# First attention scores of two heads side by side in the two 64-row halves of TensorE

## The chip, the cores and the metric

One core of one Trainium2 chip runs one program. The metric is the device time of one execution in microseconds; the kernel before has a median of 707.45 us over 3 runs (706.99 to 710.3).

## What is computed

The reference is one adaptive-layer-norm block over 8 batches of 512 tokens with 128 features. What matters here is the causal attention in it:

```python
Q = einsum('bsd,dhr,hre->bhse', x, q_U, q_V) + q_b      # 16 heads of 8 features
K = einsum('bhsr,hrd->bhsd', Pk, k_V) + k_b
scores = einsum('bhse,bhte->bhst', Q, K) * scale
scores = where(causal, scores, -1e9)
attn = softmax(scores, axis=-1)
ctx = einsum('bhst,bhtd->bhsd', attn, V)
```

After it come an output projection, a layer norm and a low-rank MLP, then a second adaptive norm and a routed mixture of 8 experts (two per token) beside a shared expert.

## The kernel before, in words

**Groups.** The 16 heads of a batch are worked in 4 groups of 4 (`GROUPS`, `JH`), so attention has 32 groups (`NG`). Queries and keys are kept as bf16 parts of three sizes; the six products of parts that count are stacked over the contraction: 6 x 8 = 48 rows (`SROWS`). Three more rows (`MROWS`) hold minus the row maximum as three bf16 parts, against ones in the key stack, which makes 51 (`QROWS`).

**Two scores.** Each group's scores are computed twice. *First scores* (`s1`, L1232) have the queries on the output partitions; VectorE takes each row's maximum from them (`take_max`, L1669). *Second scores* (`s2`, L1258) have the keys on the partitions and take the maximum off within the product; ScalarE writes their exponentials (L989), and `context` (L1280, matmuls at L1293) multiplies them with the values.

**First scores.** `S1_UNITS` lists 12 units per group: units 0 to 3 hold two heads each (query tiles 0 and 1, with 128 and 256 keys), units 4 to 11 one head each (query tiles 2 and 3, with 384 and 512 keys). A unit is one mask matmul of 128 rows (L1245: the identity times `later_q`, over the diagonal 128 keys of each head) and one product per head (L1248). The product contracts over all 128 rows: head j's query stack is in its own half of the partitions, the other half of `q_st[:, g, j]` is zero, and the key stack `k_st[:, g, j // 2]` holds two heads, one in each half. The zeros come from a zero plane in `q_d` (loaded with each query stack, L586), and from a fill by ScalarE at the start (L972).

**Second scores** already use the two halves as separate 64-row operands: masks from `lower_k`, `upper_k` and `ident_h` (L1272), products of 51 rows (L1276), the two halves into two different banks of `ps_s2`, four masks and the products of a unit in a row.

**Order of the work.** `step(n)` of every engine is written out by hand. Step n of TensorE does: s2(n) units 0 and 1; the first key tile of context(n-1); s1(n+3) units 0 and 1; in some steps the output projection O; s1 units 2 and 3; s2 units 2 and 3; the other key tiles of context(n-1); the transpose M of the split maximum (L1254); s1 units 4 and 5; in some steps the transpose T of the input (L1209), the projections K (L1223) and V (L1229); s1 units 6 and 7; in some steps the projection Q (L1223); s2 units 4 and 5; s1 units 8 to 11; in some steps the transpose U (L1216). Every fourth step has the same extras: O and K where n mod 4 is 0, V where it is 1, U and the loads of sums where it is 2, T and Q where it is 3. O begins at n = 8; K, T and Q end at n = 20; V ends at n = 25.

**Ring of banks.** S1 units, M, O, T, K, V, Q and U share three banks of `ps_r` in turn (`ring_order`, `bank` at L1173). `bank` makes TensorE wait until the tile three places before it in that order has been read: by VectorE for S1 units and O, by ScalarE for the others.

**Other queues.** SyncE (`load_stack`, L570) issues for each group two loads of query rows (L586) and two of key rows (L589); behind them stand the load of the sums (L623), the stores and loads of the maximum (L597, L607). VectorE does the maxima and between them the layer norms, the reciprocals (L1692) and the addition of O (L1685).

## Time and profile before

| | before |
|---|---|
| median of 3 runs | 707.45 us (706.99 to 710.3) |
| profiled execution, its own time | 709.68 us |
| its span, first to last instruction | 707.9 us |
| mean granted TensorE clock | 0.977 of 2.4 GHz |
| TensorE matmul, busy | 633.5 us |
| VectorE, busy | 449.8 us |
| ScalarE, busy | 409.1 us |
| GpSimd, busy | 301.6 us |

The profiled execution's own time is 1.8 us above its span; sums over pieces of the trace are sums within the span. In the rows, PE is TensorE's matmuls, DVE is VectorE, ACT is ScalarE, SPq is SyncE's queue, ps_r is the ring of banks and ps_s the four banks of the second scores. In a timeline each row is one piece: when it starts, how long it is (a matmul's own duration holds its way through the array, so two matmuls in a row overlap; what one costs is read from start to start), the engine, the line, what is written from what, how often; and in brackets how long the engine was idle before it and which instruction ended that.

### The profile page before, as it was taken

To read this page: it belongs to the slowest core of one execution; us is meant where nothing else is said; L and a number is where in the kernel's file an instruction comes from. 1 tells how busy PE (TensorE), PEld (TensorE's weight loads), DVE (VectorE), ACT (ScalarE), POOL (GpSimd) and SP (SyncE) were. 2 spreads that over 40 slices of the span, in tenths; PEclk is the share of its full clock that TensorE was granted. 3 is DMA by queue.
4 is the path that set the end of the run, shared out by engine and by line. 5 is a ranking of instruction groups with operands and counts; after the bars stand their busy time and mean duration, and the time that the engine had idled before them with its cause. 6 is when DMAs were issued, how large, how long until landed. Compare 5 with 4: busy or idle time off the path is not lost.

```text
span 707.9 us, 15411 instructions
## 1 busy us (share of the span) xinstructions
PE 633.5 (89%) x5358; PEld 418.8 (59%) x5389; DVE 449.8 (64%) x1346; ACT 409.1 (58%) x720; POOL 301.6 (43%) x480
## 2 busy tenths in 40 slices
PE   4977899998999989999978886999897999999997
PEld 3543444444444544444434665766766999999993
DVE  5759887879888776767742878777672222222227
ACT  4432667675676767656666465676433555555550
POOL 4232424243442524232313438766671454454452
PEclk9999999999999999999989998999899999999999
DMA  9552332443343344332462511211236677777879
GB/s 211 188 176 74 117 100 88 140 139 119 109 145 100 127 139 129 135 107 73 136 185 102 141 40 52 80 51 50 69 96 197 196 216 228 229 216 236 232 219 318
DMA packets 86125, 100.97 MB, mean 143 GB/s; under 512 B 13008, under 2 KB 68216, under 8 KB 85952
## 3 DMA queue, kind: packets, MB, share of 16 engines
q1 hardware_dynamic: 76896, 87.19, 40.5%
q0 software_dynamic: 4544, 9.45, 3.7%
q10 hardware_dynamic: 4608, 3.35, 1.8%
q8 instruction: 43, 0.70, 0.4%
q14 instruction: 34, 0.28, 0.1%
HBM read 60.28 MB, written 37.57 MB: 138 GB/s over the span
## 4 chain that ended last, share of the span: by engine, by line
PE 54%; DVE 13%; DMA 9%; ACT 7%; SPq 6%; issue 5%; POOL 5%; POOLq 0%; ACTq 0%; DVEq 0%
PE ps_pv L1293 9%; PE ps_r L1478 8%; PE ps_s L1468 7%; PE ps_r L1248 5%; DVE row_max L1669 5%; PE ps_r L1245 4%; PE ps_pv L1364 4%; DMA arena<-slots_d 4%; PE ps_s L1276 3%; POOL slots_d L910 3%; PE ps_r L1223 2%; PE ps_s L1372 2%; PE ps_s L1272 2%; ACT arena L1081 2%; DMA k_d<-arena_early 1%
## 5 line engine op out<-in xcount | busy, mean ns | idle before, releaser
L1669 DVE TENSOR_REDUCE row_max<-ps_r 128x1 f32<-128x384 f32 (+3 forms) x384 | 207.0, 595 | 62.4 <-PE ps_r L1248 56.4
L989 ACT ACTIVATE arena<-ps_s 128x1024 f32<-128x1024 f32 (+1 forms) x192 | 159.3, 881 | 73.1 <-PE ps_s L1276 72.4
L1245 PE MATMUL ps_r<-later_q,ident_b 128*128 128x128 bf16 (+1 forms) x384 | 91.8, 245 | 24.5 <-DVE row_max L1669 17.5
L956 POOL DMA_INDIRECT y_d<-arena,target x78 | 74.8, 959 | 88.8 <-DVE arena L1878 76.6
L1248 PE MATMUL ps_r<-arena 128*128 128x128 bf16 (+3 forms) x481 | 110.6, 299 | 0.0
L1245 PEld LDWEIGHTS ps_r<-later_q,ident_b 128*128 128x128 bf16 x384 | 36.0, 97 | 84.5 <-DVE row_max L1669 43.2
L1874 DVE TENSOR_TENSOR arena<-ps_r,arena_early 128x256 f32<-128x256 f32 x39 | 16.6, 425 | 106.9 <-PE ps_r L1478 106.9
L1293 PE MATMUL ps_pv<-arena 128*32 128x512 f32 (+3 forms) x1024 | 83.9, 446 | 0.1
L910 POOL DMA_INDIRECT slots_d<-arena,slots x64 | 65.5, 1023 | 18.2 <-issue 18.2
L1276 PE MATMUL ps_s<-arena 51*128 51x256 bf16 (+3 forms) x512 | 60.2, 300 | 0.0
L1478 PEld LDWEIGHTS ps_r<-arena 128*128 128x128 f32 x480 | 58.2, 192 | 1.5
L1248 PEld LDWEIGHTS ps_r<-arena 128*128 128x128 bf16 x512 | 50.9, 100 | 13.0 <-issue 2.5
L1478 PE MATMUL ps_r<-arena 128*128 128x128 f32 x480 | 58.3, 275 | 0.0
L1144 ACT ACTIVATE arena<-ps_s,arena 128x256 f32<-128x256 f32 x120 | 50.4, 471 | 13.5 <-PE ps_s L1468 12.8
L1468 PE MATMUL ps_s<-arena 128*128 128x256 f32 x240 | 56.8, 379 | 0.0
L831 POOL TENSOR_SCALAR neg_part<-row_max 128x16 bf16<-128x16 f32 x32 | 8.3, 259 | 90.4 <-DVE row_max L1669 90.4
L1293 PEld LDWEIGHTS ps_pv<-arena 128*32 128x32 f32 x1024 | 27.0, 110 | 32.4 <-issue 26.1
L1468 PEld LDWEIGHTS ps_s<-arena 128*128 128x128 f32 x240 | 43.3, 190 | 4.6
L1272 PE MATMUL ps_s<-ident_h,lower_k 64*128 64x64 bf16 (+1 forms) x384 | 40.0, 205 | 5.0 <-ACT arena L989 4.6
L1102 ACT ACTIVATE arena<-ps_s,cols 128x512 f32<-128x512 f32 x32 | 21.6, 686 | 31.6 <-PE ps_s L1372 30.9
L770 POOL TENSOR_TENSOR var_eps<-moments,ln_eps 128x4 f32<-128x4 f32 x24 | 4.9, 202 | 80.2 <-DVE moments L1494 80.2
L1272 PE MATMUL ps_s<-ident_h,upper_k 64*128 64x64 bf16 (+1 forms) x384 | 38.8, 198 | 0.0
(236 smaller groups left out, 1133.9 us busy)
## 6 DMA issues: line engine op xcount, KB each, us to landing
arena<-in_ew SPq DMA_DIRECT2D x30, 514.0 KB
ctx_d<-ctx_raw SPq DMA_DIRECT2D x32, 256.0 KB, 3.3
arena<-q_d SPq DMA_DIRECT2D x64, 102.0 KB
arena<-k_d SPq DMA_DIRECT2D x64, 96.0 KB
arena<-slots_d SPq DMA_DIRECT2D x39, 132.0 KB, 3.3
arena_early<-in_ew SPq DMA_DIRECT2D x9, 514.0 KB
arena<-y_d SPq DMA_DIRECT2D x8, 512.0 KB, 6.5
q_d<-arena_early SPq DMA_DIRECT2D x8, 384.0 KB, 2.8
```

The lines of the kernel that those rows point to most:

```text
L910: pool.indirect_dma_start(slots_d[:], bass.IndirectOffsetOnAxis(ap=slots[:, c, i:i + 1], axis=0), n3x[:, c, i, :], None).then_inc(scattere ...
L956: pool.indirect_dma_start(y_d[:], bass.IndirectOffsetOnAxis(ap=target[:, k, c:c + 1], axis=0), res[:, k, c, :], None).then_inc(put[k], 16)
L989: act.activation(dst, src, ACT.Exp, scale=SCALE).then_inc(exp_done, 1)
L1144: act.activation(x_hidden[:, k, f], ps_s2[:, 2 * (k % 2) + f // 2, (f % 2) * SLOTS:(f % 2 + 1) * SLOTS], ACT.Relu, bias=x_w[k][:, FF + NF ...
L1245: pe.matmul(diag, ident_b[:], later_q[:].unsqueeze(1).to_broadcast([P, len(js), P]), start=True, stop=False, skip_group_check=True)
L1248: mm = pe.matmul(bnk[:, k * keys:(k + 1) * keys], q_st[b % 2][:, g, j, i * P:(i + 1) * P], k_st[b % 2][:, g, j // 2, 0:keys], start=False, ...
L1272: pe.matmul(banks[half][:, :, at:at + HALF], stationary[whole], near, start=(at == 0), stop=False, skip_group_check=True)
L1276: mm = pe.matmul(banks[j % 2][:, k // 2, :], k_st[b % 2][rows, g, j // 2, kt * P:(kt + 1) * P], q_st[b % 2][rows, g, j, kt * P:S], start=F ...
L1293: mm = pe.matmul(ps_pv[32 * j:32 * j + 32, kt * P:S], v_sb[b % 2][:, kt, GROUPS * j + g, :], probs[:, p % 2, at:at + length], start=(kt == ...
L1468: mm = pe.matmul(ps_s2[:, 2 * (k % 2) + f // 2, (f % 2) * SLOTS:(f % 2 + 1) * SLOTS], x_w[k][:, f * P:(f + 1) * P], tok_t[:, k], start=Tru ...
L1478: mm = pe.matmul(ps_s1[:, k % 2, c * P:(c + 1) * P], x_hidden[:, k, f, c * P:(c + 1) * P], x_w[k][:, FF + f * D:FF + (f + 1) * D], start=( ...
L1669: dve.reduce_max(row_max[:, m % 2, js[0] % 2, j:j + len(js), i], src, AXIS.X).then_inc(max_taken, 1)
```

## The change

First scores are computed for a pair of units at a time. Units u and u+1 always hold heads of opposite halves; both banks are taken first, then four mask matmuls of 64 rows (two stationaries by two halves, each 64 keys wide per head), then the products of the two halves alternating, each over the 48 rows of its own half. The query stacks lose their zero padding (`q_st` has 2 heads side by side in place of 4), so the zero plane in `q_d`, its two DMAs, its rows in the loads and the fill by ScalarE go. The masks for it are slices of two wider tensors. `take_max`, the ring's order and the second scores' arithmetic are as before. `first.at` is moved on so that all that is behind `q_st` keeps its place.

```diff
-        q_st = [first.take(GROUPS, JH, S, dt=BF16) for k in range(2)]
+        q_st = [first.take(GROUPS, 2, S, dt=BF16) for k in range(2)]
+        first.at += GROUPS * 2 * S
-        q_d = dram("q_d", (2, len(PRODUCTS) + 1, P, S), BF16)
+        q_d = dram("q_d", (2, len(PRODUCTS), P, S), BF16)
...
-            later_q = sb("later_q", [P, P], BF16, until=front)
             ident_h = sb("ident_h", [P, HALF], BF16, until=front)
-            lower_k = sb("lower_k", [P, P], BF16, until=front)
-            upper_k = sb("upper_k", [P, P], BF16, until=front)
+            later_q = sb("later_q", [P, HALF + P], BF16, until=front)
+            later_k = sb("later_k", [P, HALF + P], BF16, until=front)
+            lower_q, upper_q = later_q[:, HALF:HALF + P], later_q[:, 0:P]
+            lower_k, upper_k = later_k[:, HALF:HALF + P], later_k[:, 0:P]
...
-                    sp.wait_ge(v_zeroed, 1)
-                    for k in range(2):
-                        sp.dma_start(q_d[k, len(PRODUCTS)].rearrange("p (c s) -> p c s", c=2),
-                                     zeros[:].bitcast(BF16).unsqueeze(1).to_broadcast([P, 2, S // 2])).then_inc(zero_rows, 16)
...
                         if b < 2:
                             wait(sp, k_ones, b + 1)
-                            wait(sp, q_zeroed, b + 1)
-                            wait(sp, zero_rows, 32)
...
-                                sp.dma_start(q_st[b % 2][HALF * half:HALF * half + QROWS, g, half:JH:2], q_rows[0:QROWS, heads, :])\
+                                sp.dma_start(q_st[b % 2][HALF * half:HALF * half + SROWS, g], q_rows[0:SROWS, heads, :])\
                                     .then_inc(st_loaded[g], 16)
...
-                            sp.dma_start(q_st[b % 2][row:row + MROWS, g, half:JH:2], src[:, half]).then_inc(max_loaded[m % 2], 16)
+                            sp.dma_start(q_st[b % 2][row:row + MROWS, g], src[:, half]).then_inc(max_loaded[m % 2], 16)
...
-                    for stack in q_st:
-                        act.activation(stack[:].rearrange("p g j s -> p (g j s)").bitcast(F32), zeros[:, 0:1].to_broadcast([P, GROUPS * JH * S // 2]), ACT.Copy)\
-                            .then_inc(q_zeroed, 1)
...
-                        for u in units:
+                        for u in units[::2]:
                             i, js = S1_UNITS[u]
-                            n = NS1 * m + u
+                            keys = P * (i + 1)
                             if u == 0:
                                 pe.wait_ge(st_loaded[g], 64 * (b + 1))
-                            bnk = bank("S", n)
-                            keys = P * (i + 1)
-                            diag = bnk[:, 0:len(js) * keys].rearrange("p (j s) -> p j s", j=len(js))[:, :, keys - P:keys]
-                            pe.matmul(diag, ident_b[:], later_q[:].unsqueeze(1).to_broadcast([P, len(js), P]), start=True, stop=False,
-                                      skip_group_check=True)
+                            banks = [bank("S", NS1 * m + u + half)[:, 0:len(js) * keys].rearrange("p (j s) -> p j s", s=keys) for half in range(2)]
+                            for stationary, at in ((lower_q, keys - P), (upper_q, keys - HALF)):
+                                for half in range(2):
+                                    whole = slice(HALF * half, HALF * half + HALF)
+                                    near = ident_h[whole].unsqueeze(1).to_broadcast([HALF, len(js), HALF])
+                                    pe.matmul(banks[half][:, :, at:at + HALF], stationary[whole], near, start=(at == keys - P), stop=False,
+                                              skip_group_check=True)
                             for k, j in enumerate(js):
-                                mm = pe.matmul(bnk[:, k * keys:(k + 1) * keys], q_st[b % 2][:, g, j, i * P:(i + 1) * P],
-                                               k_st[b % 2][:, g, j // 2, 0:keys], start=False, stop=True, skip_group_check=True)
-                            mm.then_inc(s1_done, 1)
+                                for half in range(2):
+                                    rows = slice(HALF * half, HALF * half + SROWS)
+                                    mm = pe.matmul(banks[half][:, k, :], q_st[b % 2][rows, g, j // 2, i * P:(i + 1) * P],
+                                                   k_st[b % 2][rows, g, j // 2, 0:keys], start=False, stop=True, skip_group_check=True)
+                                    if k == len(js) - 1:
+                                        mm.then_inc(s1_done, 1)
```

GpSimd builds the mask tensors at the start with one memset and one selection fewer, on 192 columns in place of 128.

## Rows read from the trace of the kernel before

**Rows 1.** The page: busy time, share of the span, instructions of each engine.

```profile
PE 633.5 (89%) x5358; PEld 418.8 (59%) x5389; DVE 449.8 (64%) x1346; ACT 409.1 (58%) x720; POOL 301.6 (43%) x480
```

**Rows 2.** Stretch, busy us of PE, PEld, DVE, ACT, POOL, clock, DMA share, GB/s.

```profile
60.00:80.00 20.00, 14.54 (x125) 6.82 (x128) 18.06 (x41) 11.15 (x17) 7.49 (x17) 1.00 0.28 94
79.00:384.00 305.00, 280.52 (x3214) 140.99 (x3235) 225.47 (x547) 205.08 (x295) 102.93 (x218) 0.99 0.37 122
```

**Rows 3.** Waits of VectorE, in total, times, longest.

```profile
DVE row_max L1669 <- PE ps_r L1248: 56.4, 80, 1.8
```

**Rows 4.** Timeline of TensorE, step 18 and the end of step 17.

```profile
250.52 0.23 PE L1245 MATMUL ps_r<-later_q,ident_b 128*128 128x128 bf16 x1 [0.69 <-DVE row_max L1669]
...
250.90 0.20 PE L1272 MATMUL ps_s<-ident_h,lower_k 64*128 64x64 bf16 x2
...
251.18 0.19 PE L1272 MATMUL ps_s<-ident_h,lower_k 64*128 64x64 bf16 x2
...
252.55 0.28 PE L1245 MATMUL ps_r<-later_q,ident_b 128*128 128x256 bf16 x1
...
253.47 0.28 PE L1245 MATMUL ps_r<-later_q,ident_b 128*128 128x256 bf16 x1
...
253.90 0.20 PE L1272 MATMUL ps_s<-ident_h,lower_k 64*128 64x64 bf16 x2
...
254.14 0.19 PE L1272 MATMUL ps_s<-ident_h,lower_k 64*128 64x64 bf16 x2
...
256.06 0.23 PE L1245 MATMUL ps_r<-later_q,ident_b 128*128 128x128 bf16 x1
...
256.28 0.22 PE L1245 MATMUL ps_r<-later_q,ident_b 128*128 128x128 bf16 x1
...
257.10 0.23 PE L1245 MATMUL ps_r<-later_q,ident_b 128*128 128x128 bf16 x1 [0.21 <-DVE row_max L1669]
...
257.42 0.23 PE L1272 MATMUL ps_s<-ident_h,lower_k 64*128 64x128 bf16 x2
...
257.77 0.22 PE L1272 MATMUL ps_s<-ident_h,lower_k 64*128 64x128 bf16 x2
```

**Rows 5.** Timeline of VectorE, step 18.

```profile
252.99 1.95 DVE L1669 TENSOR_REDUCE row_max<-ps_r 128x2 f32<-128x256 f32 x4 [0.73 <-PE ps_r L1248]
...
256.49 1.95 DVE L1669 TENSOR_REDUCE row_max<-ps_r 128x1 f32<-128x384 f32 x4 [1.04 <-PE ps_r L1248]
...
258.86 1.88 DVE L1669 TENSOR_REDUCE row_max<-ps_r 128x1 f32<-128x512 f32 x3
```

**Rows 6.** Timeline of TensorE, step 20, with O and K.

```profile
274.13 1.11 PE L1303 MATMUL ps_r<-w_out,ctx_n 128*128 128x128 f32 x8
275.08 0.27 PE L1245 MATMUL ps_r<-later_q,ident_b 128*128 128x256 bf16 x1
...
275.40 0.27 PE L1245 MATMUL ps_r<-later_q,ident_b 128*128 128x256 bf16 x1
...
275.83 0.20 PE L1272 MATMUL ps_s<-ident_h,lower_k 64*128 64x64 bf16 x2
...
277.81 0.24 PE L1254 MATMUL ps_r<-ident_b,neg_part 128*48 128x128 bf16 x1
```

**Rows 7.** Timeline of VectorE, step 20: reading O.

```profile
276.81 0.68 DVE L1685 TENSOR_TENSOR h_sb<-ps_r,h_sb 128x512 f32<-128x512 f32 x1
```

**Rows 8.** Timeline of TensorE, step 19: the Q projection.

```profile
268.44 1.10 PE L1223 MATMUL ps_r<-arena_early,w_qkv 128*128 128x512 f32 x2 [0.20 <-ACT arena_early L996]
```

**Rows 9.** Timeline of SyncE's queue: one query and one key load.

```profile
255.35 0.72 SPq L586 DMA_DIRECT2D arena<-q_d  x1
256.12 0.57 SPq L589 DMA_DIRECT2D arena<-k_d  x1
```

**Rows 10.** Chain that ended last, at the start of the kernel.

```profile
1.71 8.06 DMA arena<-in_w_mod
```

**Rows 11.** Timeline of ScalarE: its first work after the fill.

```profile
21.63 0.78 ACT L996 ACTIVATE arena_early<-ps_r,cols 128x512 f32<-128x512 f32 x1 [8.51 <-PE ps_r L1209]
```

32 lines of the change are left out of this document (15 added, 17 removed).

## The prediction

> **What bounds the kernel now.** Read first the page's busy times: TensorE is busy for 89% of the span and no other engine above 64% [rows 1]. That says "TensorE", but it is an average over two stages. So next the busy time by stretch: in the attention stage, 79 to 384 us, TensorE is busy for 280.5 of 305 us, VectorE for 225.5, ScalarE for 205.1 [rows 2]. A kernel bound by TensorE alone would show nobody waiting on the way; here VectorE's row maxima wait 56.4 us for first scores [rows 3], and TensorE waits for row maxima too, 0.69 us in the first of rows 4. The two take turns, and only a timeline of one step tells who ends each turn. Read step 18, VectorE beside TensorE. VectorE reads units 8 to 11 without a pause (1.88 us for three, 258.86 to 260.74) [rows 5], and unit 11 can start only when unit 8's bank is read: that is the 0.69 us wait. Then TensorE works alone (second scores, context, units 0 and 1) while VectorE runs dry: 0.73 us idle before unit 0, 1.04 us before unit 4 [rows 5]. So the loop is: unit 8 read, unit 11, s2 units 0 and 1, context, unit 0, unit 0 read, unit 3 (it needs unit 0's bank), s2, context, M, unit 4, the readings of units 4 to 8. First scores are on this loop only at four places; the others lie beside VectorE's readings.
>
> **What the change takes from TensorE.** The second scores already have the new form, so their rows price it. A pair with 512 keys (four masks of 64 rows, two products side by side) takes 250.90 to 251.18, 0.28 us; with 384 keys 253.90 to 254.14, 0.24; with 2 x 256 keys 257.42 to 257.77, 0.35 [rows 4]. A pair with 2 x 128 keys isn't shown alone; I take 0.24 (0.35 less 256 columns at the 128 columns per 0.05 us by which 0.24 and 0.28 differ; bounds 0.24 and 0.35). The old form costs 0.22 per unit with 384 keys (256.06 to 256.28) [rows 4] and 0.32 per unit with 2 x 256 keys (275.08 to 275.40) [rows 6]; for 512 and 2 x 128 keys I estimate 0.27 and 0.23 by the same 0.05. A step's first scores fall from 2x0.23 + 2x0.32 + 4x0.22 + 4x0.27 = 3.06 us to 0.24 + 0.35 + 2x0.24 + 2x0.28 = 1.63.
>
> A second saving is the turn from 128-row to 64-row work. Unit 3 starts at 253.47 and the next s2 mask at 253.90, 0.43 us, where the unit itself costs 0.32 [rows 4, 6]: some 0.1 us to change over. After the change first and second scores both have 64 rows and follow each other without it, at four places in a plain step; I take 0.09 each. Together TensorE sheds 1.43 + 0.36 = 1.8 us per step, 52 us over the 29 steps (0 to 28) that hold both kinds.
>
> The Trainium skill's "TensorEngine Tiling (Array Packing)" speaks for a large gain under "Theoretical Speedup" (up to 2x for a contraction of 64 or less) and against it under "PSUM Bottleneck" (tiling speeds up the matmuls and not the reading of PSUM). By the first alone the sum would be the 52 us, by the second nothing. The rows side with the second, though not wholly; both are rivals below.
>
> **What of it reaches the end: a plain step.** Step 18, from the same reading of unit 8. TensorE's s2 comes 0.09 sooner (no change over), so units 0 and 1 start at 252.46. Unit 0 is read from 0.44 us after its start (252.99 less 252.55), so from 252.90, and takes 0.43 (an estimate for 256 of 512 columns, from 1.95 for units 0 to 3) [rows 4, 5]. The pair (2, 3) needs unit 0's bank, as unit 3 does now: it starts at 253.38, and s2 follows at 253.73 in place of 253.90. Gain 0.17. Context and M pass it on: unit 4 starts at 255.89 and is read from 256.32 (the 0.43 of 256.06 to 256.49). Now the pairing costs: unit 6 doesn't wait for unit 4 today, only unit 7 does (257.10, with 0.21 us idle) [rows 4]. The pair (6, 7) waits for it: 256.32 + 0.55 + 0.06 = 256.93, readable at 257.36, while VectorE would have taken unit 6 at 256.32 + 2x0.47 = 257.26. The pause of 0.10 gives a part back: **gain 0.08**. TensorE's other 1.7 us become waiting. In a step with V (7 of the steps) the pair (6, 7) waits in the same way for the reading of unit 5 and the whole gain is gone: 0.
>
> **Steps with more on TensorE.** Step 20 holds O and K. Now O starts at 274.13, units 2 and 3 at 275.08 and s2 at 275.83 [rows 6]: 0.75 us of TensorE with nothing to wait for, since units 0 and 1 are read beside O. The pair costs 0.35, and no change over follows: 0.40 saved here. Of it some 0.1 is lost because M must wait until O is read (L1685 [rows 7] starts once unit 3 is read, and M needs that bank), then the pair (4, 5) before K and no change over after the pair (6, 7) give 0.2 back: **gain 0.5** in the four steps 8, 12, 16, 20. Step 4 has K alone: 0.25, and step 0 the same; steps 24 and 28 have O alone: 0.3 each. Steps with T and Q (3, 7, 11, 15, 19): T and then Q are waited for through ScalarE (268.44, idle 0.20) [rows 8]; the pairs ahead of them bring them 0.25 sooner, and their reading releases the next units and exponentials: **0.25** each. Steps 23 and 27, plain: 0.1.
>
> Sum: 4x0.5 + 2x0.25 + 2x0.3 + 5x0.25 + 2x0.1 + 7x0.08 (n mod 4 = 2) + 7x0 = 5.1 us.
>
> **Loads.** A query load is issued in 0.72 us, a key load, which has the form that the query load gets (48 rows, one stretch per row), in 0.57 [rows 9]: 0.15 less, 64 times. SyncE is mostly ahead; it counts once in the first groups, where four query loads stand ahead of the first store of a maximum: 0.6 us. I keep the sums' load at nothing; it is covered by slack except in three or four steps, worth up to 0.3 each.
>
> **The start.** ScalarE's fill goes, but ScalarE then idles 8.51 us [rows 11]: nothing. The two zero DMAs (256 KB) stand behind the w_mod load that bounds the start (8.06 us) [rows 10]; as they are issued behind it, 0, at most 1 us if they share its engines: I take 0.1. GpSimd's masks have no waiter: 0.
>
> Total 5.1 + 0.6 + 0.1 = 5.8 us. Against the profiled execution, span 707.9 becomes 702.1 and its own time 709.68 becomes 703.9. That execution was 2.2 us above the median, so the median of 707.45 goes to 701.6. The stage behind attention is not touched and starts 5.8 us sooner.
>
> **Rivals.**
> (a) *All gains are eaten* (no change within 0.5%, which is 3.5 us, about what a measurement of this kernel can tell from none). VectorE's reading with its pauses bounds each step, the pauses for pairs cost 0.1 more in each than I worked out: 29x0.1 = 2.9 us, gain 2.9, 704.5. For it: VectorE has 225 us of work in 305 [rows 2] and I found one kind of step with no gain. Against: the O and K steps, where nothing of VectorE's is near. Chance 0.25. The PSUM bottleneck of the Trainium skill's "TensorEngine Tiling (Array Packing)" would be this in its strict form.
> (b) *More comes through*: each change over (0.36 per step) is on the path: 29x0.36 = 10.4 us, 697.0. For it: they are on TensorE between VectorE's waits. Against: the pair waits sit behind them. Chance 0.12. That all 52 us come through (655) has 0.01, since VectorE's readings and waits stand in the loop. The 2x rule of the same page of the Trainium skill would be that.
> (c) *Slower: pairs starve VectorE.* A pair's two banks come only when both halves are done, and starting it takes two free banks of three. While VectorE reads one unit of 512 columns (0.60 us from start to start, 1.88 for three [rows 5]) the next pair must be released and become readable: 0.06 (unit 4, read from 256.49 for 0.55, lets unit 7 start at 257.10) plus 0.48 (0.43 for 384 columns and 0.05 for 128 more) [rows 4, 5], 0.54 in all. It decides if a pair takes 0.06 us longer than the second scores' rows say. If the halves ran one after the other (+0.21), units 10/11, 2/3, 4/5 and 6/7 would each add 0.15 to 0.2 to the loop: 0.7 x 29 = 20 us against 5.8: 721.5. A milder form, with the load of the sums late at the end of every fourth step (the pair (0, 1) then needs unit 11 read, one of its units doesn't now), costs 0.3 x 8 = 2.4 and stays in (a). Against: the second scores overlap with these shapes. Chance 0.05.
> (d) *The clock falls* because TensorE idles more. It would be busy some 7.5 of 10 us; at 60 to 80 us it is busy 14.54 of 20 with a granted clock of 1.00 [rows 2]. 2% of the stage at 1.2 GHz would cost 3 us: 704.6, in (a).
>
> **How the numbers follow.** The forecast has 0.57, (a) 0.25, (b) 0.13 with its extreme, (c) 0.05. Predicted 701.6. The range takes in (b) at 697.0 and (a) up to 706.0: 697.0 to 706.0. Faster by over 0.5% (below 703.9): most of the forecast's and (b)'s chance and little of (a), 0.66. Same 0.28, slower 0.06.
>
> **What would show it.** Right: L1248's matmuls start in twos, within 0.01 us of each other; TensorE's busy time in attention drops by 35 to 55 us, while the waits for row maxima grow by nearly as much; step 18's length is within 0.1 us of before, and a step with O and K is 0.4 to 0.6 shorter; VectorE has a new pause before unit 6; L586 takes 0.57 us. Wrong: plain steps shorter by 0.3 or more (b), pauses of VectorE inside units 8 to 11 (c), or a clock below 0.99 between 79 and 384 us (d).

## The result, and the profile after

The changed kernel takes 746.24 us (median of 10 runs, 739.72 to 752.8) where the kernel before takes 709.39 (10 runs on the same chip, 705.65 to 711.45): a ratio of 1.0504, with a 95% interval of 1.0463 to 1.0546. The forecast was 701.6, so even its sign was wrong. The profiled execution took 742.52 us by its own time, with a span of 740.8, 32.9 us above that of before.

First the page: the busy times that answer to [rows 1], and the clock in 40 slices. In the clock's line a 9 is nine tenths or more of full speed, a 5 is half.

```profile
PE 616.9 (83%) x5773; PEld 406.9 (55%) x5773; DVE 456.0 (62%) x1346; ACT 402.2 (54%) x718; POOL 301.1 (41%) x478
...
PEclk9975588999798798999798999899999999999999
```

The same line of the kernel before:

```profile
PEclk9999999999999999999989998999899999999999
```

TensorE's busy time fell by only 16.6 us, where its matmuls were to shed some 50. The reason is in the second line: slices 3 to 22 (37 to 407 us) hold the first scores of the start and nearly all of attention, and eleven of these twenty are below nine tenths; before it was one. (The first two digits say nothing: the trace's clock record begins only at 42.3 us, 47.9 before, and a Q projection at 22.50 us takes 2.06 us, where one at 70.03 us, at half clock, takes 2.05.) The busy time by stretch shows what that means (columns as in [rows 2]: stretch, its length, busy us of PE, PEld, DVE, ACT, POOL, clock, DMA share, GB/s). The first two rows answer to [rows 2].

```profile
60.00:80.00 20.00, 13.49 (x109) 6.19 (x108) 14.85 (x36) 6.43 (x10) 4.79 (x14) 0.50 0.15 43
79.00:384.00 305.00, 241.77 (x3239) 120.46 (x3237) 225.27 (x531) 186.31 (x271) 97.98 (x204) 0.89 0.32 103
...
45.80:83.30 37.50, 24.15 (x197) 11.43 (x197) 26.69 (x64) 9.66 (x16) 9.07 (x22) 0.50 0.32 99
...
182.30:185.70 3.40, 3.40 (x26) 0.88 (x25) 1.67 (x3) 1.94 (x2) 1.65 (x6) 0.50 0.38 108
192.50:202.80 10.30, 8.74 (x74) 3.65 (x78) 6.42 (x12) 4.40 (x6) 4.87 (x10) 0.50 0.26 79
```

The granted clock is 0.50, which is 1.2 of 2.4 GHz, in one long stretch at the start (45.8 to 83.3 us) and again and again in the stage: 0.89 on the mean of 305 us is 0.11 x 305 x 2 = 67 us at half clock, against 6 before.

Where do the 32.9 us of the span lie? The matmuls of the context are a good ruler, since both kernels have 1024 of them, with the first at the end of the start and the last at the end of attention (median and extremes in ns, then the start of the first and of the last, in us). Before:

```profile
L1293 PE MATMUL ps_pv<-arena x1024: 272/486/1061, 78.7 to 383.6; 128*32 128x512 f32 x43, 128*32 128x256 f32 x43, 128*32 128x128 f32 x43, 128*32 128x384 f32 x42
```

And after:

```profile
L1289 PE MATMUL ps_pv<-arena x1024: 272/486/1062, 86.7 to 419.0; 128*32 128x512 f32 x43, 128*32 128x256 f32 x43, 128*32 128x128 f32 x43, 128*32 128x384 f32 x42
```

The start is longer by 8.0 us, the stage by 27.4 (332.3 in place of 304.9), and what lies behind it is shorter by 2.5. So two things are to be explained, and the clock is a suspect for both. Inside the stage the granted clock also tells where to compare step with step: five steps from the 4th context to the 9th run at full clock in both kernels. After:

```profile
123.40:173.09 49.69, 39.50 (x593) 20.44 (x592) 40.02 (x98) 35.38 (x53) 19.85 (x40) 1.00 0.37 118
```

The same five steps before:

```profile
108.27:157.87 49.60, 46.97 (x529) 23.37 (x532) 39.28 (x98) 35.50 (x53) 19.85 (x40) 1.00 0.37 121
```

TensorE has 7.47 us less to do in five steps, 1.5 per step (1.8 were forecast), VectorE nearly the same (0.7 us more), and the five steps take 0.09 us *longer*. At full clock the change gives nothing and costs nothing. The waits say where the freed time of TensorE went (waiting engine and line, releaser, total, times, longest). They answer to [rows 3].

```profile
DVE row_max L1665 <- PE ps_r L1243: 92.8, 121, 3.0
...
PE ps_r L1238 <- DVE row_max L1665: 71.1, 99, 2.2
```

The second of them in the kernel before:

```profile
PE ps_r L1245 <- DVE row_max L1669: 17.5, 42, 1.7
```

VectorE waits 92.8 us for first scores in place of 56.4, and TensorE waits 71.1 us for row maxima in place of 17.5. Both wait more for each other.

Step by step the stage falls into two parts. Take the 31 stretches from the first matmul of one context to the first of the next. Twelve of them have no half clock in either kernel, and they are 0.01 us longer than before on the mean (none by more than 0.2 either way). The other 19 are 1.44 us longer on the mean, 27.3 us together: all that the stage has lost.

The pairs themselves are as forecast. A timeline of TensorE in steps 16 and 17, where pairs of the sizes of [rows 4] and the O of [rows 6] can be read from start to start:

```profile
259.14 1.16 PE L1299 MATMUL ps_r<-w_out,ctx_n 128*128 128x128 f32 x8
260.23 0.29 PE L1238 MATMUL ps_r<-ident_h,later_q 64*128 64x128 bf16 x4
260.35 0.38 PE L1243 MATMUL ps_r<-arena 48*128 48x256 bf16 x4
260.57 0.22 PE L1268 MATMUL ps_s<-ident_h,later_k 64*128 64x64 bf16 x4
...
264.55 0.23 PE L1238 MATMUL ps_r<-ident_h,later_q 64*128 64x64 bf16 x4
264.61 0.34 PE L1243 MATMUL ps_r<-arena 48*128 48x384 bf16 x2
264.77 0.29 PE L1268 MATMUL ps_s<-ident_h,later_k 64*128 64x128 bf16 x4
...
267.25 0.23 PE L1238 MATMUL ps_r<-ident_h,later_q 64*128 64x64 bf16 x4 [0.87 <-DVE row_max L1665]
267.30 0.40 PE L1243 MATMUL ps_r<-arena 48*128 48x512 bf16 x2
267.52 0.24 PE L1268 MATMUL ps_s<-ident_h,later_k 64*128 64x64 bf16 x4
```

A pair with 2 x 256 keys takes 0.34 us (forecast 0.35), with 384 keys 0.22 (0.24), with 512 keys 0.27 (0.28). What is not as forecast is the release. The last pair starts at 267.25 (weights, mask) when unit 8 has been read. By the trace's event times that reading ends at 267.101: 0.145 us lie between, where the kernel before needs 0.055 (reading ends 259.547, matmul at 259.604). Between the two, the trace after has a semaphore wait as an instruction of its own, at 267.140: `bank` is called twice, and two waits do not fit on one matmul. 109 of the 192 pairs have two waits for row maxima, with such an instruction ahead of the weights. The time is the same all through: 100 pairs that TensorE stood waiting for start 0.145 to 0.147 us behind the reading; before, such a unit mostly starts 0.055 to 0.057 behind it.

### The profile page after: what moved, and what is told of

Its sections match the earlier page's. It is cut to its first block, busy times and chain, and to the rows that moved or that the text cites. A ratio compares the mean times of both kernels' runs of the same rounds, so it can differ in the third digit from the quotient of the medians.

```text
span 740.8 us, 16355 instructions
## 1 busy us (share of the span) xinstructions
PE 616.9 (83%) x5773; PEld 406.9 (55%) x5773; DVE 456.0 (62%) x1346; ACT 402.2 (54%) x718; POOL 301.1 (41%) x478
## 4 chain that ended last, share of the span: by engine, by line
PE 52%; DVE 17%; DMA 8%; ACT 7%; issue 6%; SPq 5%; POOL 5%; ACTq 0%; POOLq 0%; DVEq 0%
PE ps_pv L1289 9%; DVE row_max L1665 9%; PE ps_r L1474 7%; PE ps_s L1464 7%; PE ps_r L1238 4%; PE ps_r L1243 4%; PE ps_pv L1360 3%; PE ps_s L1272 3%; POOL slots_d L904 3%; DMA arena<-slots_d 2%; PE ps_r L1214 2%; PE ps_s L1368 2%; ACT arena L1072 2%; DMA arena<-y_d 2%; PE ps_s L1268 1%
## 5 line engine op out<-in xcount | busy, mean ns | idle before, releaser
L1665 DVE TENSOR_REDUCE row_max<-ps_r 128x1 f32<-128x384 f32 (+3 forms) x384 | 213.3, 596 | 95.0 <-PE ps_r L1243 92.8
L1238 PE MATMUL ps_r<-ident_h,later_q 64*128 64x64 bf16 (+1 forms) x768 | 51.5, 212 | 76.5 <-DVE row_max L1665 71.1
L1238 PEld LDWEIGHTS ps_r<-ident_h,later_q 64*128 64x128 bf16 x768 | 26.2, 96 | 144.7 <-DVE row_max L1665 73.6
L1289 PE MATMUL ps_pv<-arena 128*32 128x512 f32 (+3 forms) x1024 | 97.2, 503 | 0.1
L1870 DVE TENSOR_TENSOR arena<-ps_r,arena_early 128x256 f32<-128x256 f32 x39 | 16.6, 425 | 107.4 <-PE ps_r L1474 107.4
L1243 PE MATMUL ps_r<-arena 48*128 48x384 bf16 (+3 forms) x512 | 76.6, 331 | 0.0
L1272 PE MATMUL ps_s<-arena 51*128 51x256 bf16 (+3 forms) x512 | 68.7, 327 | 0.0
L1268 PE MATMUL ps_s<-ident_h,later_k 64*128 64x64 bf16 (+1 forms) x768 | 51.9, 209 | 4.2 <-ACT arena L980 3.8
L1268 PEld LDWEIGHTS ps_s<-ident_h,later_k 64*128 64x128 bf16 x768 | 39.8, 101 | 28.2 <-issue 12.3
L1289 PEld LDWEIGHTS ps_pv<-arena 128*32 128x32 f32 x1024 | 28.7, 118 | 39.1 <-issue 31.4
L766 POOL TENSOR_TENSOR var_eps<-moments,ln_eps 128x4 f32<-128x4 f32 x24 | 4.9, 203 | 92.8 <-DVE moments L1490 92.8
L1093 ACT ACTIVATE arena<-ps_s,cols 128x512 f32<-128x512 f32 x32 | 21.7, 686 | 31.5 <-PE ps_s L1368 30.8
L1360 PE MATMUL ps_pv<-w_fc,arena 128*128 128x128 f32 x256 | 33.8, 296 | 1.6 <-ACT arena L1072 1.6
```

Source lines behind the costliest of these rows:

```text
L1238: pe.matmul(banks[half][:, :, at:at + HALF], stationary[whole], near, start=(at == keys - P), stop=False, skip_group_check=True)
L1243: mm = pe.matmul(banks[half][:, k, :], q_st[b % 2][rows, g, j // 2, i * P:(i + 1) * P], k_st[b % 2][rows, g, j // 2, 0:keys], start=False, ...
L1268: pe.matmul(banks[half][:, :, at:at + HALF], stationary[whole], near, start=(at == 0), stop=False, skip_group_check=True)
L1272: mm = pe.matmul(banks[j % 2][:, k // 2, :], k_st[b % 2][rows, g, j // 2, kt * P:(kt + 1) * P], q_st[b % 2][rows, g, j // 2, kt * P:S], st ...
L1289: mm = pe.matmul(ps_pv[32 * j:32 * j + 32, kt * P:S], v_sb[b % 2][:, kt, GROUPS * j + g, :], probs[:, p % 2, at:at + length], start=(kt == ...
L1360: mm = pe.matmul(ps_pv[:, i * P:(i + 1) * P], hidden[:, k, i * P:(i + 1) * P], w_fc2[:, k, :], start=(k == 0), stop=(k == NF - 1))
```

## The experiments

Eleven kernels were run. Their measurements share a ruler, so one table serves all. "First" is the start of the first context's matmul, "stage" the time from there to the start of the last one, "half" what of the stage the trace's clock record has at 1.2 GHz, "five steps" the stretch from the 4th context to the 9th, at clock 1.00 in every kernel. All are of the profiled execution, in us, which can lie some us from the median: e5's took 713.30 us by its own time (median 718.60), e3's 728.55 (724.23) and e11's 715.38 (709.74), the last two the slowest of their kernels, and e3's is outside its ratio. The ratio is against the kernel before, timed on the same chip; the chips differ from kernel to kernel, so two kernels are best compared by their ratios.

| kernel | first | stage | half | five steps | ratio (95%) |
|---|---|---|---|---|---|
| before | 78.7 | 304.9 | 7 | 49.60 | |
| after | 86.7 | 332.3 | 72 | 49.69 | 1.0504 (1.0463 to 1.0546) |
| e1: one wait per pair | 86.6 | 324.8 | 62 | 48.95 | 1.0372 (1.0332 to 1.0412) |
| e2: after, with fill | 86.8 | 314.3 | 10 | 49.97 | 1.0221 (1.0188 to 1.0255) |
| e3: unit by unit, 64 rows | 83.6 | 320.1 | 49 | 48.67 | 1.0184 (1.0116 to 1.0253) |
| e4: before, with the pairs' waits | 84.3 | 326.6 | 5 | 54.30 | 1.0396 (1.0363 to 1.0430) |
| e5: one wait, fill | 82.9 | 308.9 | 6 | 49.96 | 1.0169 (1.0108 to 1.0231) |
| e6: unit by unit, fill | 101.1 | 302.3 | 7 | 49.05 | 1.0260 (1.0201 to 1.0319) |
| e8: e2 with fill of 64 rows | 90.7 | 315.7 | 21 | 50.28 | 1.0301 (1.0254 to 1.0347) |
| e9: unit by unit, fill elsewhere | 94.8 | 301.9 | 1 | 49.87 | 1.0228 (1.0190 to 1.0266) |
| e10: one wait, fill elsewhere | 82.8 | 309.2 | 10 | 50.24 | 1.0149 (1.0100 to 1.0199) |
| e11: before, with e9's fill | 79.7 | 306.0 | 0 | 50.24 | 1.0031 (0.9997 to 1.0065) |
| e12: e10's start, e9's stage | 83.9 | 304.1 | 3 | 50.20 | 1.0066 (1.0037 to 1.0095) |

### e1: one wait per pair

VectorE reads in order, so where both of the tiles that a pair waits for are units, the wait for the later one is enough.

```diff
-                    def bank(name, k):
+                    def bank(name, k, also=None):
                         at = PLACE[name, k]
+                        if also is not None:
+                            later = PLACE["S", also] - 3
+                            if at >= 3 and RING[at - 3][0] == "S" and RING[later][0] == "S":
+                                return ring(name, k)
...
-                            banks = [bank("S", NS1 * m + u + half)[:, 0:len(js) * keys].rearrange("p (j s) -> p j s", s=keys) for half in range(2)]
+                            banks = [bank("S", NS1 * m + u + half, NS1 * m + u + 1 if half == 0 else None)[:, 0:len(js) * keys].rearrange("p (j s) -> p j s", s=keys) for half in range(2)]
```

> The changed kernel, but where both banks of a pair were last read by VectorE, TensorE waits once, for the later of the two, in place of twice. In the changed kernel the wait that stands by itself and the one on the weight load follow each other: the first mask matmul starts 0.145 us after the reading that frees the pair, against 0.055 before. Theory W (the pairs' waits are the loss): of some three such releases per step on the loop, each 0.06 us shorter, 29 steps: 5 us faster than the changed kernel, some 741. Theory C (the clock is the loss, 0.5 of full for a fifth of the attention stage): at best the same 5 us, mean granted clock in attention stays below 0.93, and the time stays above 735.

Measured: 735.76 us, 10.5 below the change as it was (9 by the ratios), twice the 5 us that either theory gave it. The five steps at full clock fall from 49.69 to 48.95, 0.15 us per step, which over 31 steps is 4.6 us. The stage fell by 7.5; the other 2.9 go with 10 us less at half clock. The second wait instruction is real, but most of the loss is still there, and so is the half clock.

### e2: work of no use in the idle time

Two matmuls of 128 rows and 512 columns go into the pair's first bank (the masks clear it afterwards), ahead of pairs (2, 3), (6, 7) and (10, 11), once that bank is free and while the second is waited for.

```diff
-                            banks = [bank("S", NS1 * m + u + half)[:, 0:len(js) * keys].rearrange("p (j s) -> p j s", s=keys) for half in range(2)]
+                            banks = []
+                            for half in range(2):
+                                banks.append(bank("S", NS1 * m + u + half)[:, 0:len(js) * keys].rearrange("p (j s) -> p j s", s=keys))
+                                if half == 0 and u in (2, 6, 10):
+                                    for extra in range(2):
+                                        pe.matmul(ring("S", NS1 * m + u), ident_b[:], k_st[b % 2][:, g, 0, :], start=True, stop=True, skip_group_check=True)
```

> The changed kernel with two idle-time matmuls (identity by a key stack, 512 columns, 128 rows) into the first bank of the pairs (2,3), (6,7) and (10,11), after that bank is free and before the wait for the second; the masks clear the bank behind them, so the scores are the same. They add TensorE work of 0.43 us three times a step, nearly all in time in which it waits. Theory C: the granted clock in attention goes back from 0.89 to 0.97 or more and the time falls from 746 to 712 to 722. Theory W: the clock may go up, but the time stays within 5 us of 746 or gets longer.

Measured: 724.79 us, 3 us above the range of the theory of the clock and far from the other's. A kernel that does strictly more on TensorE than the changed one is 21.5 us faster (20 by the ratios). The time at half clock in the stage fell from 72 to 10 us and the stage by 18.0, although the five steps at full clock are 0.28 us longer with the fill. This shows that the clock is the larger part of the loss in the stage. The start did not change (86.8): the fill there came at only three pairs of six. But its clock was at 0.50 only until 73.2 us, and not until 83.3, and that brought the first context no sooner.

### e3 and e4: the row form and the pairing, one without the other

e3 keeps the 64-row masks and 48-row products but takes bank after bank, as the kernel before. e4 keeps the 128-row form of the kernel before and takes the two banks of a pair together. First e3, against the change:

```diff
-                            banks = [bank("S", NS1 * m + u + half)[:, 0:len(js) * keys].rearrange("p (j s) -> p j s", s=keys) for half in range(2)]
-                            for stationary, at in ((lower_q, keys - P), (upper_q, keys - HALF)):
-                                for half in range(2):
...
+                            for half in range(2):
+                                into = bank("S", NS1 * m + u + half)[:, 0:len(js) * keys].rearrange("p (j s) -> p j s", s=keys)
...
+                                for stationary, at in ((lower_q, keys - P), (upper_q, keys - HALF)):
...
+                                for k, j in enumerate(js):
...
+                                mm.then_inc(s1_done, 1)
```

And e4, against the kernel before:

```diff
-                            bnk = bank("S", n)
+                            bnk = bank("S", n) if u % 2 == 0 else ring("S", n)
+                            if u % 2 == 0:
+                                bank("S", n + 1)
```

> The changed kernel with 64-row masks and 48-row products, but unit by unit: bank of unit u, its two masks and products, then bank of unit u+1 and its. It undoes the pairs' waits and the alternating order, and keeps the 64-row form and the smaller query stacks. Theory W: the loss goes, some 700 to 707. Theory C: TensorE has again nearly the work of before where the halves don't overlap, so the clock is at 0.95 or more and the time 700 to 712; if the halves overlap across units, the clock stays low (below 0.93) and the time is 720 to 740. The last would speak for C and against W.

> The kernel before with only the pairs' waits: ahead of each even unit TensorE waits for the banks of units u and u+1, the matmuls are those of before (128 rows, one unit after the other). So unit u moves behind the wait at three places of a plain step (0.32 + 0.22 + 0.27 = 0.8 us) and each release is 0.06 later. Theory W: 1.0 us per step, 29 steps, 735 to 740 at a clock near 0.97. Theory C: TensorE's work is that of before over a step 10% longer; if that is enough for the clock to fall, it shows below 0.93 and the time is 745 or more; otherwise as W says, and then the loss of the changed kernel, whose waits cost less than these, isn't explained by them.

Measured: 724.23 us for e3 (715.67 to 728.55) and 735.59 for e4. Each part alone loses, and in a different way. The whole stage of e3:

```profile
83.60:403.70 320.10, 280.79 (x3578) 140.40 (x3577) 228.00 (x547) 204.94 (x294) 103.24 (x217) 0.92 0.35 115
```

And of e4:

```profile
84.30:410.90 326.60, 278.93 (x3215) 142.93 (x3241) 233.76 (x546) 204.69 (x294) 103.09 (x217) 0.99 0.34 114
```

e3 has a clock of 0.92, but its five steps at full clock take 48.67 us, 0.93 *less* than before: 0.19 per step. e4 has a clock of 0.99 and loses 21.7 us of stage all the same, nearly all with its clock full, by its waits (some 3 us are the stretching of VectorE's work told of at the end). Read the two lines against each other: TensorE is busy for 279 of 327 us (85%) in e4 and for 281 of 320 (88%) in e3, and it is the busier one that loses the clock. At half clock a matmul lasts longer, which adds to e3's busy time; but in the five steps at full clock it is the same, 46.81 of 54.30 us (86%) in e4 and 43.27 of 48.67 (89%) in e3. What differs is the row form of the first scores, with what belongs to it (smaller query stacks, no fill by ScalarE).

### e5, e6, e8: fill at the start, fill by unit, fill of 64 rows

e5 is e1 with e2's fill, and fill ahead of every pair in the first three groups. e6 is e3 with one fill matmul ahead of units 9 and 10, and of every unit in the first three groups. e8 is e2 with 64 rows in the fill matmuls in place of 128. In e5:

```diff
...
+                            fills = 2 if m < LAG or u in (2, 6, 10) else 0
...
+                                for extra in range(fills if half == 0 else 0):
+                                    pe.matmul(ring("S", NS1 * m + u), ident_b[:], k_st[b % 2][:, g, 0, :], start=True, stop=True, skip_group_check=True)
```

In e6, against e3:

```diff
+                                if m < LAG or u + half in (9, 10):
+                                    pe.matmul(ring("S", NS1 * m + u + half), ident_b[:], k_st[b % 2][:, g, 0, :], start=True, stop=True, skip_group_check=True)
```

And in e8, against e2:

```diff
-                                        pe.matmul(ring("S", NS1 * m + u), ident_b[:], k_st[b % 2][:, g, 0, :], start=True, stop=True, skip_group_check=True)
+                                        pe.matmul(ring("S", NS1 * m + u), ident_b[0:HALF], k_st[b % 2][0:HALF, g, 0, :], start=True, stop=True, skip_group_check=True)
```

> The changed kernel with both cures together: the 128-row idle-time matmuls of the earlier run at pairs (2,3), (6,7), (10,11) and, in the three groups that are scored before the second scores begin, at every pair; and one wait for two at the other pairs. Clock and waits as separate losses: the waits' saving at the unfilled pairs is a few us, the start's clock comes back (5 to 8 us at the first context): 712 to 718. If instead the start's 8 us is the pairs' waits and not the clock, the first context stays at 86 us and the time at 721 or more.

> The unit-by-unit 64-row form (no pairs' waits) with one idle-time matmul of 128 rows and 512 columns ahead of units 9 and 10, and ahead of every unit in the first three groups. Clock theory: the granted clock returns to 0.97 or more and the time to 700 to 709, the first context to 80 us or sooner. If something else in the 64-row form costs the time, it stays at 715 or more with the clock back.

> As the earlier run with idle-time matmuls, but each of 64 rows in place of 128: the same columns and the same TensorE time. In the last runs 255 us of TensorE busy time in 300 went with a granted clock of 0.99 where first scores used 128 rows, and 265 in 300 with 0.92 where they used 48. If the rows at work count for the clock, this one is worse than the run with 128 rows: clock in attention 0.90 to 0.95, time 728 to 742. If only busy time counts: the same as with 128 rows, 0.97 or more and 722 to 727.

Measured: 718.60, 726.04 and 729.97 us. In e5, of the 27.4 us that the stage had lost 4.0 are left. That isn't the sum of e1 and e2 (27.6 us below the change, where theirs are 10.5 and 21.5): the pairs with fill still have both waits, and e5's five steps are those of e2 (49.96 and 49.97). It has the clock of e2 and an earlier start. e6 has the clock and the units' form in the stage, and its 302.3 us are 2.6 *less* than before; but its start is ruined: 101.1 us, where e3 had 83.6. The fill there, 512 columns ahead of every unit and itself at half clock, standing in the way of the first scores would explain it, and the 256 columns of e9 below cost less, but a run with the start alone changed is missing. The kernel was expected at 700 to 709 us. e8 is to tell rows from columns: the fill has the same columns at the same places, only half the rows, and in its trace it buys less. The stage has 21 us at half clock where e2 has 10, the start is 3.9 us longer, and the kernel is 5 us slower than e2; the two intervals only touch. The evidence is weaker than it looks: the trace is of one of e8's two slower executions (732.10 us, mean clock 0.932), and of the two faster ones (727.8) one has a mean of 0.983, above all four of e2 (0.955 to 0.971). The stage's clock of 0.97 is above the 0.90 to 0.95 that was expected, too.

### e9, e10, e11: the same fill in the context's bank

The fill now goes into the context's bank, once what stood there has been read, and ahead of the wait for a free bank of the ring: in the first three groups 256 columns ahead of every unit (e10: 512 per pair), later three times 512 columns around units 10 and 11. e9 is e3 with it, e10 is e1 with it. e11 is the control, the kernel *before* with e9's fill.

```diff
+                    def fill(m, u):
+                        start, steady = {u: 1 for u in range(NS1)}, {10: 1, 11: 2}
+                        times, columns = (start.get(u, 0), 256) if m < LAG else (steady.get(u, 0), 512)
+                        if times and m >= LAG:
+                            wait(pe, ctx_out, m - LAG)
+                        b, g = divmod(m, GROUPS)
+                        for k in range(times):
+                            pe.matmul(ps_pv[:, 0:columns], ident_b[:], k_st[b % 2][:, g, 0, 0:columns], start=True, stop=True, skip_group_check=True)
```

> The unit-by-unit 64-row form (no pairs' waits) with idle-time matmuls of 128 rows into the context's bank, which is free at that time: one of 512 columns ahead of the wait for unit 10's bank and two ahead of unit 11's, and in the first three groups one of 256 columns ahead of every unit. The earlier filled form took 299.0 us from its first to its last context (before: 301.6) and lost 0.1 us at each of two readings per step to filling that stood in the way, but 22 us at the start. Clock theory: start near 82 us in place of 101, 293 to 298 us between the contexts, time 700 to 709, a tie with the kernel before or slightly faster. If the 64-row form has a loss of its own beside the clock, 712 or more at a granted clock of 0.97 or more.

> The pairs as in the changed kernel, one wait for two, with the same filling as the unit-by-unit kernel beside it (two ahead of each pair at the start, three of 512 columns ahead of the pair (10,11)). The difference of the two is what waiting for two banks costs at full clock. My blind reckoning gave the pairs' waits 0.1 us in a plain step over what they hide, 3 us in all: then 703 to 712. If the pairs' waits are worse (each pair's first reading also comes later), 8 us or more over the other: 710 to 720.

> Control: the kernel before with the same filling as the unit-by-unit kernel. Its clock is 0.99 in attention already, so within 3 us of 708 if filling in idle time is free and the clock is all that it does; the start at half clock may end a little sooner (706). If it is slower by 5 us or more, filling has a price of its own, and the other kernels' filled times hold it too.

Measured: 723.70, 717.77 and 709.74 us. e11 is the kernel before, within the error: the fill does not pay there, and doesn't hurt. Its five steps are 0.64 us longer than before, so this fill costs 0.13 us per step, some 4 us over the stage. Its stage is only 1.1 us longer, for its last steps run at full clock where the kernel before has 7 us at half.

e9 and e10 are above the ranges that the theory of the clock gave them (700 to 709 and 703 to 712). e10 was to show by its distance from e9 what the pairs' waits cost at full clock: its five steps are 0.37 us longer, 2.3 us over the stage, but by its ratio it is the faster of the two, since its start is 12 us shorter.

e9 against e11 is the cleanest pair of all: the same units, order and fill, and only the row form (with its smaller query stacks) differs. In the stage, with nearly all of it at full clock in both, e9 wins: 301.9 against 306.0 us (some 3 of these 4.1 us are VectorE's stretching again), 0.37 in the five steps. At the start it loses 15 us. (The two traces are not alike: e9's is of its fastest execution, 721.30 us, e11's of its slowest, 715.38, which is 5 us longer behind attention.) Two stretches of e9, and its five steps:

```profile
48.00:58.00 10.00, 10.00 (x47) 4.51 (x46) 5.89 (x15) 0.60 (x1) 0.93 (x4) 0.50 0.52 162
60.00:90.00 30.00, 29.37 (x161) 11.68 (x161) 18.66 (x42) 7.79 (x13) 5.89 (x14) 0.50 0.13 38
124.97:174.84 49.87, 47.07 (x607) 22.67 (x607) 39.30 (x99) 35.57 (x53) 20.05 (x40) 1.00 0.37 117
```

The same of e11:

```profile
48.00:58.00 10.00, 8.13 (x52) 4.14 (x50) 9.07 (x23) 0.87 (x2) 1.48 (x6) 0.88 0.39 133
60.00:90.00 30.00, 25.43 (x250) 13.10 (x248) 25.59 (x62) 16.77 (x25) 10.75 (x24) 1.00 0.29 95
109.55:159.79 50.24, 49.24 (x548) 24.90 (x546) 39.56 (x99) 35.42 (x53) 20.05 (x40) 1.00 0.36 120
```

e9's TensorE is busy for 10.00 of 10 us, then for 29.37 of 30, and the clock stays at 0.50. e11's is busy for 25.43 of 30 and has 1.00. The Trainium skill's "TensorE: Matmul & The Clock Gate", Part 1, has the clock follow how busy TensorE has been. These rows don't agree with it if busy means time with a matmul under way; the measurement decides. (One caution: at half clock each matmul lasts twice as long, so 10.00 us of busy time is less work than it looks, 161 matmuls in 30 us against 250, so the second row alone could be an effect of the fallen clock.)

That the fallen clock costs the time is not shown here as it is in the stage. The mean clock of e9's six executions is 0.939, 0.940, 0.952, 0.953, 0.987 and 0.989, and all six took 721.3 to 724.3 us. Of the changed kernel, an execution with 0.953 took 739.72 us and one with 0.912 took 739.97. As the clock record of these traces begins only at 25 to 48 us, a mean can be too high; how far that explains it, no trace tells. So what the clock costs is read here from the steps of the traces, and not from the means.

### e12: the parts that were best

e10's pairs with fill in the first three groups, e9's units with fill from then on.

> Pairs with one wait and fill in the first three groups (as in the run with one wait and fill in the context bank), units alone with fill in the context bank afterwards. My theory (the clock of the start, and the pair's wait for two banks, are what the change loses beside the half clock): first context near 83 us, the 31 steps behind it some 298 us at a granted clock of 0.96 to 0.99, the rest as before (327 us): 708 us, 705 to 713, within 1% of the kernel before. Rival (the start's half clock lasts into the stage as it did with units and fill): first context at 90 us or later, 712 to 716 us.

Measured: 714.25 us, ratio 1.0066 (1.0037 to 1.0095), 1.3 us above the range that my theory gave it. The stage is 304.1 us, 0.8 below the kernel before, and the start 5.2 above it; the stretch from 47.8 to 71.6 us is at clock 0.50:

```profile
47.80:71.60 23.80, 19.71 (x125) 6.97 (x124) 16.95 (x44) 2.05 (x5) 3.65 (x13) 0.50 0.35 104
```

No version of the change beat the kernel before. At full clock, what the row form gains in the steps (e3: 48.67 against 49.60) the fill that keeps the clock takes back (e9: 49.87, e12: 50.20); and what e12 still loses lies in the start.

## Why the prediction was wrong

**What failed first: rival (d), "the clock falls because TensorE idles more", at 3 us.** The price was a guess of 2% of the stage at 1.2 GHz. It was 72 us of 332, or 22%. The argument that made it small was that the kernel before has 14.54 busy us of 20 at a clock of 1.00 between 60 and 80 us [rows 2]. That row is of a kernel whose first scores have 128 rows, and it says nothing of one where they have 64: the same 20 us after the change have 13.49 busy us, nearly as many, and a clock of 0.50 (part of those busy us is the half clock itself: 109 matmuls in place of 125). With the clock full, the stage would be near 305.5 us (304.9 plus 6.2 times the 0.09 that five steps are longer); it is 332.3. So 27 us go with the fallen clock, 0.41 for each of the 65 us more at half clock; work that TensorE alone bounds would lose 0.5. e1 and e3, with 55 and 43 us more at half clock than before, stand 24 and 21 us above what their own five steps give in the same way: 0.43 and 0.49. Without the stretching of VectorE's work told of at the end, which these sums hold too (1.9, 0.7 and 3.9 us more of it than before), it is 0.38, 0.42 and 0.40. That the clock is the cause, and not only goes with it, rests on e2: more work, full clock, 18 us off the stage.

**The release of a bank, priced at 0.06.** It is 0.145 for a pair, because a pair waits for two banks with two instructions. e1 gives 0.15 us per step back. The priced pause ahead of unit 6 and the new one ahead of unit 2 are there: VectorE idles before the pairs (2, 3) and (6, 7) for 0.3 to 0.8 us. Rival (c), that pairs starve VectorE, named this mechanism, but looked for it inside units 8 to 11, and there VectorE reads on: 2.60 us for four units at 266.41. Its milder form is what the change has.

```profile
259.24 0.76 DVE L1665 TENSOR_REDUCE row_max<-ps_r 128x2 f32<-128x256 f32 x2 [1.00 <-PE ps_r L1243]
260.77 1.29 DVE L1665 TENSOR_REDUCE row_max<-ps_r 128x2 f32<-128x512 f32 x2 [0.77 <-PE ps_r L1243]
...
263.38 1.02 DVE L1665 TENSOR_REDUCE row_max<-ps_r 128x1 f32<-128x384 f32 x2
264.97 1.02 DVE L1665 TENSOR_REDUCE row_max<-ps_r 128x1 f32<-128x384 f32 x2 [0.56 <-PE ps_r L1243]
...
266.41 2.60 DVE L1665 TENSOR_REDUCE row_max<-ps_r 128x1 f32<-128x512 f32 x4
```

**The start, priced as a gain of 0.1 and 0.6 for the loads.** I costed what the change takes from it (the fill by ScalarE, two DMAs) and not what it does to it: the first three groups have no second scores and no context, so first scores are most of what TensorE has there. With 64 rows the clock falls, and with pairs TensorE and VectorE take strict turns (TensorE waits 0.58 and 1.04 us for a row maximum ahead of the pairs at 65.15 and 67.42 us). The Q projection of [rows 8] takes 2.05 us there in place of 1.10. The first context comes 8.0 us late. e5 and e10 (82.9 and 82.8) show that one wait and fill together give half of it back; where the other half goes was not separated. It isn't the clock alone: e4 has the rows of before and the pairs' waits, its trace has half clock for only 10 and 3 us between 45 and 83 us, and its first context still comes at 84.3, 5.6 late; e3, units without pairs and at 0.50 from 30.7 to 85.3 us, has 83.6; and e2, with 10 us less at half clock behind 45 us than the change, gains nothing there.

**The steady gain, 5.1 us over the stage, came near only for a kernel that isn't this one.** Without pairs and at full clock (e3) the five steps are 0.93 us shorter than before; by the prediction's own terms they should be 0.25 (step 4) + 0 + 0.08 + 0.25 + 0.5 (step 8) = 1.08. That the sums are near each other is in part luck: those terms have the pairs' pauses in them, which e3 hasn't, and step by step e3 gains 0.21, 0.11, 0.21, 0.14 and 0.26. With pairs and one wait (e1) the five steps gain 0.65; with two waits, as the change has it, nothing. The four steps with O, and K behind it (8, 12, 16, 20), all without half clock, are each 0.17 us shorter after the change, where 0.5 was forecast. What was sound is the finding that most of the 52 us of freed TensorE time becomes waiting. One size can be named: step 8's pair (2, 3) behind O. From O's start to the second scores are 1.43 us after (259.14 to 260.57) and were 1.70 (274.13 to 275.83) [rows 6]: 0.27 saved and not 0.40, since the change over from 128 to 64 rows now stands behind O, 1.09 us to the pair in place of 0.95.

**The rest.** The w_mod load takes 7.96 us in place of 8.06 [rows 10], the 0.1 of the forecast, though one load in one trace doesn't show that the two DMAs were the reason. ScalarE without its fill idles 16.44 us ahead of its first work in place of 8.51 [rows 11], and that work starts at 21.57 in place of 21.63 us: nothing is gained. The query load's issue (L582) takes 0.54 to 0.60 us where 0.57 was forecast:

```profile
277.00 0.54 SPq L582 DMA_DIRECT2D arena<-q_d  x1
277.59 0.60 SPq L585 DMA_DIRECT2D arena<-k_d  x1
```

Of the prediction's list of signs, the longer waits for maxima, the matmuls in twos (0.02 us apart where it had 0.01), the pause ahead of unit 6 and L586 came as foretold. The step with O and K that was to be 0.4 to 0.6 shorter is 0.17 shorter, and step 18, 5.4 us of it at half clock, is 2.3 us longer where 0.1 was the bound. "A clock below 0.99 between 79 and 384 us" stood there as what would make it wrong, and did. The Trainium skill's "PSUM Bottleneck" (in "TensorEngine Tiling (Array Packing)"), by which the steady gain would be nothing, is not borne out strictly: e3 gains 0.19 us per step. The 2x rule of the same page is far off, too.

## What to carry to other kernels

Before work is taken off TensorE, or its matmuls are given fewer rows, read the granted clock of the kernel as it stands and ask what holds it up: with half the rows in first scores, TensorE had a sixth less to do in a step here, and the kernel got 5% slower. Price a change of the clock by rows with matmuls of the *new* form, and where there are none, as a rival with tens of us on it. And where two tiles are taken together in place of one after the other, count the waits: two on one instruction become an instruction more, 0.09 us at each, on a loop in which two engines take turns.

## What the runs showed of the hardware

**The form of the matmuls goes with the clock.** e3 against e4, e9 against e11 and e8 against e2 each change the rows and hold the rest as fast as they can: 0.92 against 0.99 in the stage, 0.50 against 1.00 at the start, 21 us of half clock against 10 (the weakest of the three). How the chip counts is not shown by this.

**VectorE's operations on two tensors stretch beside GpSimd's.** In some steps the four pieces of the layer norm (L1508 or L1513, two tensors and a scalar) last over 3 us together and not 1.13. VectorE's timeline after the change:

```profile
201.44 3.18 DVE L1508 SCALAR_TENSOR_TENSOR arena_early<-x_sb,moments,arena_early 128x128 f32<-128x128 f32 x4
```

The four pieces alone (shortest, median and longest in ns, then the first and the last start):

```profile
L1508 DVE SCALAR_TENSOR_TENSOR arena_early<-x_sb,moments,arena_early x4: 340/848/1378, 201.4 to 204.3; 128x128 f32<-128x128 f32 x4
```

GpSimd at the same time:

```profile
200.18 1.26 POOL L851 TENSOR_TENSOR ctx_n<-ctx_t,rec_rows 128x512 f32<-128x512 f32 x1 [2.68 <-DMA rec_rows<-rec_d]
201.40 1.27 POOL L866 TENSOR_TENSOR h_sb<-h_sb,fc_bias 128x512 f32<-128x512 f32 x1
202.63 1.32 POOL L873 TENSOR_TENSOR h_sb<-h_sb,out_bias 128x512 f32<-128x512 f32 x1
```

The pieces that start beside a GpSimd operation on two tensors take about as long as that does: 1.36 and 1.38 us in place of 0.34. The Trainium skill's "GPSIMD Engine Reference" (Specifications) has the two share their SBUF interfaces, in contention where the VectorE instruction has two SBUF inputs; the trace agrees. Whether the two meet depends on when a DMA lands (L851 waits for the reciprocals), so it differs from kernel to kernel: the stage of the kernel before has 2.1 us of it (what its pieces last beyond 0.35 us each), after 4.1, e11 3.1, e10 5.2, e9 0.2. That is 5 of the 7.3 us by which e10's stage is longer than e9's, and it is a reason to compare kernels by steps and not only by their sums: a difference of 2 to 5 us between two kernels can be this alone.
